# Layer 0 of a two-layer graph network: message units dealt anew, logits made turned, gathered rows turned by adding products

## Chip, cores and metric

One NeuronCore of a Trainium2 chip runs the whole program in one launch. The metric is device time in microseconds, the median of the runs; smaller is better.

## What is computed

6250 nodes of 160 features (64 scalars, 32 vectors of 3), 200000 edges sorted by destination, two graph layers with a normalization ahead of each. The change is in layer 0, an attention over edges. Cut to what matters here:

```python
msg_s = (s_n @ Ws_src)[src] + (s_n @ Ws_dst)[dst]            # 64 per edge
msg_v = (v_n . Wv_src)[src] + (v_n . Wv_dst)[dst]            # 32 x 3 per edge
w1 = rbf @ W_rbf                                             # 16 radial numbers per edge
m1_s, m1_v = _cg_tp(msg_s, msg_v, y0, y1, *w1)               # products with the edge's y
a = (m1_s @ W_alpha).reshape(e, H, 16)
a = sum(where(a > 0, a, 0.2 * a) * alpha_dot, axis=-1)       # 4 logits per edge
alpha = softmax of a over the edges of a destination
val_s, val_v = m1_s @ Ws_val, m1_v . Wv_val, gated by sigmoids
m2_s, m2_v = _cg_tp(val_s, val_v, y0, y1, *w2)
agg = segment_sum(alpha * (m2 . W_vlin), dst)
```

Everything is float32. `_cg_tp` multiplies scalars and vectors of the message with y0 and y1: plain, dot and cross products.

## The kernel before

The node tables `src_tab` and `dst_tab` (6250 rows of 160) are made first. Layer 0 then goes through 391 groups of 512 edges (4 tiles of 128). Layer 1 follows with its own loop and is not touched.

**One group** passes through these steps. POOL gathers 8 times 128 rows by indirect DMA (L727: `got_src`, `got_dst`), adds the two (L737, `msg`) and multiplies the radial numbers, laid out as 8 slots of 16 rows, with the y of the slot (L744, `edge`). PE turns `msg` by 8 transposes into two PSUM halves (L780: columns 0 to 127 and 32 to 159), ACT copies both to SBUF (L903). PE multiplies `edge` with `w_edge` (L774, `weigh`: four products of 64 rows, 512 wide, that give the edge weights of four blocks of 128 units), and DVE multiplies each of the four with a turned half (L1037, `blocks`). PE then makes the message per tile (L785): two products give `scalars` (160 columns: 64 values, 32 gates, 64 logit parts) and three give `vectors`. ACT takes tanh and relu (L946, L948). DVE makes the logits from the 64 parts (L1118 leaky, L1121 times `alpha_dot`, L1125 sum over 16) and ACT spreads each over 32 columns (L918). PE turns the spread logits (L798), DVE adds a mask and takes the highest (L1102, `top`), raises the running peak (L987 to L995), ACT takes the exponential (L958), PE turns the weights (L803), ACT copies them (L966). DVE makes the gated values (L1131 to L1141) and their products with y (L1048 to L1064), ACT a part of them (L907). PE sums products by weights (L809, 32 records), ACT holds the sums (L912), PE projects them (L818), and DVE adds them to the window of 32 destinations (L998, L1005). Where a group's destinations go past two blocks of 32, further windows run (`more`, L1019 and others).

**The order of work** is written out by hand: every engine has one `step(g)` that does the parts of groups g, g-1 and g-2 in a fixed order, with semaphores between engines, and buffers of two slots. PE's step is: edge weights of blocks 0 and 1 of g; sums of g-2; edge weights of blocks 2 and 3; projection of g-2; turn of the logits of g-1; messages of g (four scalar tiles, three vector tiles); turn of the weights of g-1; the last vector tile; turn of `msg` of g+1. DVE's step begins with blocks 0 and 1 of g and ends with the gated values of g. POOL's step adds and scales group g+2 and gathers group g+4. SP's queue loads `rbf`, y and the destination numbers, each after a wait on the step that frees the buffer.

Each f32 product on PE is two records of the trace, each transpose one.

Of the kernel before, what the change touches and what calls it, by code (L numbers as in the profile page):

```python
# [43 lines left out]
MSG_COLS = ((0, 160), (160, 288), (288, 384), (384, 544), (544, 672))  # L44
# [39 lines left out]
def program(nc, ctx, A, out):  # L84
# [36 lines left out]
    w_msg = sb0("w_msg", [P, 672])  # L121
# [3 lines left out]
    adot = sb0("adot", [P, HEADS * AS])  # L125
# [14 lines left out]
    with ExitStack() as sx:  # L140
# [11 lines left out]
        msg_scale = tmp("msg_scale", [P, 3])  # L152
# [7 lines left out]
        with nc.Block() as block:  # L160
            @block.sync
            def _(sp):
# [9 lines left out]
                put(adot[:], A["alpha_dot"].partition_broadcast(P))  # L172
# [7 lines left out]
                def edge_rows(half, k):  # L180
                    return slice(64 * half + NB * k, 64 * half + NB * k + NB)

                put(w_edge[edge_rows(0, 0), 0, 0:32], Wr[:, o_ss:o_ss + 32])
                put(w_edge[edge_rows(1, 0), 0, 0:32], Wr[:, o_sv:o_sv + 32])
                put(w_edge[edge_rows(0, 0), 1, 96:128], Wr[:, o_ss + 32:o_ss + 64])
                put(w_edge[edge_rows(1, 0), 1, 96:128], Wr[:, o_sv + 32:o_sv + 64])
                for j in range(3):
                    c = slice(32 * j, 32 * j + 32)
                    c1 = slice(32 * j + 32, 32 * j + 64)
                    put(w_edge[edge_rows(0, j + 1), 0, c1], Wr[:, o_vv0:o_vv0 + 32])  # L190
                    put(w_edge[edge_rows(1, (j + 1) % 3 + 1), 0, c1], Wr[:, o_vv1:o_vv1 + 32])
                    put(w_edge[edge_rows(0, 0), 1, c], Wr[:, o_vs:o_vs + 32])
                    put(w_edge[edge_rows(1, (j + 2) % 3 + 1), 1, c], Wr[:, o_vv1:o_vv1 + 32])

                Wa, Ws, Wv = A["W_alpha"], A["Ws_val"], A["Wv_val"]
                by_a, by_b, by_cv, by_cs, by_d = (c[0] for c in MSG_COLS)
                for first, rows, frm in [(by_a, slice(0, 32), slice(0, 32)), (by_cs, slice(96, 128), slice(32, 64))] + [
                        (by_a, slice(32 * j + 32, 32 * j + 64), slice(64, 96)) for j in range(3)]:
                    put(w_msg[rows, first:first + 64], Ws[frm, :])
                    put(w_msg[rows, first + 96:first + 160], Wa[frm, :])  # L200
                put(w_msg[0:32, by_b + 96:by_b + 128], Wv[0:32, :])
                put(w_msg[96:128, by_d + 96:by_d + 128], Wv[32:64, :])
                for j in range(3):
                    r, r1 = slice(32 * j, 32 * j + 32), slice(32 * j + 32, 32 * j + 64)
                    u, w = 32 * ((j + 2) % 3), 32 * ((j + 1) % 3)
                    put(w_msg[r1, by_b + u:by_b + u + 32], Wv[96:128, :])
                    put(w_msg[r, by_cv + 32 * j:by_cv + 32 * j + 32], Wv[64:96, :])
                    put(w_msg[r, by_d + w:by_d + w + 32], Wv[96:128, :])
                put(val_t[:, 0, 0:32], A["Ws_val_t"][:, 0:32])
                for j in range(3):  # L210
                    put(val_t[:, 0, 32 + 32 * j:64 + 32 * j], A["Ws_val_t"][:, 64:96])
# [59 lines left out]
            def _(dve):  # L271
                for t in (w_edge, w_msg, w_val, w_n0v, w_n1v, w_out, w_last, val_t):
                    last = dve.memset(t[:], 0.0)
# [4 lines left out]
                for r in range(0, P, 32):  # L278
                    dve.memset(msg_scale[r:r + 32, 0:1], R3 if r else 1.0)
                    dve.memset(msg_scale[r:r + 32, 1:2], R2 if r else 1.0)  # L280
                    last = dve.memset(msg_scale[r:r + 32, 2:3], -R2 if r < 96 else 1.0)
# [10 lines left out]
                dve.tensor_copy(w_msg[:, 64:96], psum[0][:, 0:32])  # L292
                chain.step(dve.tensor_copy(w_msg[96:128, 448:480], psum[0][96:128, 512:544]))
                for k, (c0, c1) in enumerate((MSG_COLS[0], MSG_COLS[1], MSG_COLS[4])):
                    dve.tensor_scalar(w_msg[:, c0:c1], w_msg[:, c0:c1], msg_scale[:, k:k + 1], None, ALU.mult)
# [218 lines left out]

def group_of(ap, g):

    return ap[g] if isinstance(g, int) else ap[bass.ds(g, 1)].squeeze(0)

def layer0(nc, ctx, A, K):
    (ident, iota_col, least_bc, idx_all, w_edge, w_msg, w_val, adot, psum, src_tab, dst_tab, peak, sums) = (K[n] for n in (  # L520
        "ident", "iota_col", "least_bc", "idx_all", "w_edge", "w_msg", "w_val", "adot", "psum", "src_tab", "dst_tab",
        "peak", "sums"))
    s = {n: ctx.enter_context(nc.semaphore("l0_" + n)) for n in (
        "edge0", "edge1", "edge_y0", "edge_y1", "dst0", "dst1", "got0", "got1", "indexed", "summed", "scaled",
        "turned", "turned_copied", "weighed", "block_done", "message", "message_s", "tanh", "scalars", "leaky", "vector",
        "gated", "logit", "logit_step", "logit_wide", "geometry", "product", "scaled_y", "sum_copied", "projected",
# [4 lines left out]
    with ExitStack() as sx:  # L531
# [12 lines left out]
        with ExitStack() as tx:  # L544
# [11 lines left out]
            with nc.Block() as block:  # L556
# [9 lines left out]
                def _(dve):  # L566
# [3 lines left out]
                    for i in range(2):  # L570
                        dve.memset(y8[i][64:96, :], 1.0)
                        dve.memset(product[i][:, :, 0, 96:97], 1.0)
                        dve.memset(product[i][:, :, 0, 97:P], 0.0)
# [1312 lines left out]
```

## Time and profile before

| | |
|---|---|
| runs | 8556.0 us median of 3 (8549.87 to 8561.03) |
| profiled execution | 8633.86 us, its span 8632.0 us |
| mean granted TensorE clock | 0.904 |
| busy, share of the span | PE 86%, PEld 67%, DVE 83%, ACT 39%, POOL 68% |
| layer 0, message products from first to last | 330.8 to 6122.3 us |

A busy share is the part of the span in which an engine had an instruction under way. The ends of PE's records are modelled; their starts are recorded. A row of the timeline joins instructions of one line that follow each other closely: start, time from the first start to the last end, engine, line, how many.

### The profile page before, as it was taken

The page shows a single profiled execution, that of the slowest core. Times are in us where ns is not written, and L with a number is a line of the kernel's source. Part 1 is how long each engine was busy: PE and PEld are TensorE (multiplying, and loading weights), DVE is VectorE, ACT ScalarE, POOL GpSimd, SP SyncE. Part 2 cuts the span into 40 slices and gives each one's busy share as a digit, 9 for nine tenths or more (in the row PEclk, how much of TensorE's full clock was granted, in tenths as well). Part 3 has the DMA queues.
Part 4 walks back from the last instruction along what each step waited for, and adds up shares of the span by engine and source line. Part 5 has one row for each costly group of instructions (what it writes and reads, how often), then busy time and mean ns, then how long its engine had stood idle before and what let it go on. Part 6 is the DMA issues. An engine that isn't in the chain of part 4 may idle for free. (4 is left out here: it accounts for less than half of the span.)

```text
span 8632.0 us, 227004 instructions
## 1 busy us (share of the span) xinstructions
PE 7425.0 (86%) x64208; PEld 5794.9 (67%) x64209; DVE 7147.6 (83%) x17670; ACT 3326.6 (39%) x8767; POOL 5905.0 (68%) x5894
## 2 busy tenths in 40 slices
PE   2589899999999999999999999888876777777777
PEld 1477777777777877788787887776654444444445
DVE  4688899999999999999999999776447888888885
ACT  1233344444444444444444444333223333333333
POOL 0588777777777777777777777655006777777772
PEclk8799999999999999999999999988657777777778
DMA  4344444444444444444444444332003333333331
GB/s 53 75 92 92 92 97 100 101 100 100 102 100 101 102 100 101 100 101 102 100 100 102 101 100 101 83 75 67 8 16 67 74 73 74 73 73 73 74 73 44
DMA packets 616628, 725.62 MB, mean 84 GB/s; under 512 B 284132, under 2 KB 390884, under 8 KB 616573
## 3 DMA queue, kind: packets, MB, share of 16 engines
q0 software_dynamic: 225408, 385.00, 20.8%
q1 hardware_dynamic: 391165, 339.92, 15.9%
q8 instruction: 30, 0.49, 0.0%
q14 instruction: 25, 0.20, 0.0%
HBM read 708.40 MB, written 16.06 MB: 84 GB/s over the span
## 5 line engine op out<-in xcount | busy, mean ns | idle before, releaser
L785 PE MATMUL bank_pair<-w_msg,blocks 128*128 128x160 f32 (+2 forms) x15640 | 2098.1, 290 | 169.0 <-DVE blocks L1037 143.8
L785 PEld LDWEIGHTS bank_pair<-w_msg,blocks 128*128 128x128 f32 x15640 | 1992.2, 194 | 260.8 <-DVE blocks L1037 260.8
L727 POOL DMA_INDIRECT got_src<-src_tab,idx x1564 | 1683.8, 1077 | 659.4 <-POOL idx L721 358.5
L727 POOL DMA_INDIRECT got_dst<-dst_tab,idx x1564 | 1526.7, 976 | 528.8 <-issue 507.2
L1518 POOL DMA_INDIRECT gotf<-f_tab,idx x1568 | 1512.9, 965 | 516.7 <-issue 387.9
L809 PEld LDWEIGHTS bank_pair<-weights_t,product 128*128 128x128 f32 x12896 | 1497.5, 195 | 309.3 <-issue 294.9
L809 PE MATMUL bank_pair<-weights_t,product 128*128 128x128 f32 x12896 | 1574.3, 281 | 8.9 <-ACT weights_t L939 8.2
L774 PE MATMUL bank_pair<-edge,w_edge 64*128 64x512 f32 x3128 | 884.8, 642 | 13.8 <-DVE blocks L1037 13.8
L946 ACT ACTIVATE rl<-bank_pair 128x256 f32<-128x256 f32 x391 | 149.8, 383 | 1838.2 <-PE bank_pair L785 1838.2
L1554 PE MATMUL bank_pair<-val,to_node 128*64 128x193 f32 x6272 | 834.2, 425 | 2.9 <-DVE total L1692 1.7
L1548 PE MATMUL bank_pair<-w_fc,hid 64*128 64x192 f32 x3136 | 446.2, 411 | 448.2 <-DVE val L1685 439.1
L1554 PEld LDWEIGHTS bank_pair<-val,to_node 128*64 128x64 f32 x6272 | 531.1, 175 | 316.2 <-issue 199.7
L1548 PEld LDWEIGHTS bank_pair<-w_fc,hid 64*128 64x128 f32 x3136 | 309.0, 226 | 626.4 <-issue 335.2
L1624 ACT ACTIVATE val<-pre,y_edge 128x160 f32<-128x160 f32 x1568 | 543.2, 417 | 464.2 <-DVE pre L1667 434.6
L907 ACT ACTIVATE product<-gated,y_edge 128x96 f32<-128x96 f32 x1564 | 458.1, 363 | 600.3 <-DVE gated L1141 600.1
L744 POOL TENSOR_TENSOR edge<-rbf,y 128x512 f32<-128x512 f32 x391 | 500.5, 1280 | 196.9 <-PE bank_pair L785 189.4
L737 POOL TENSOR_TENSOR msg<-got_src,got_dst 128x640 f32<-128x640 f32 x391 | 606.4, 1551 | 14.3 <-PE bank_pair L774 7.7
L1005 DVE SCALAR_TENSOR_TENSOR sums<-sums,factors,win_scaled 128x41 f32 x806 | 478.2, 633 | 93.0 <-DVE win_scaled L998 92.7
L1037 DVE TENSOR_TENSOR blocks<-bank_pair,turned_low 128x512 f32<-128x512 f32 x782 | 500.8, 680 | 33.4 <-PE bank_pair L774 28.7
L1037 DVE TENSOR_TENSOR blocks<-bank_pair,turned_high 128x512 f32<-128x512 f32 x782 | 502.2, 683 | 25.1 <-PE bank_pair L774 22.0
L1060 DVE TENSOR_TENSOR product<-gated,y_edge 128x1024 f32<-128x1024 f32 x391 | 476.8, 1220 | 0.0
L780 PE MATMUL bank_pair<-ident,msg 128*128 128x128 f32 x3128 | 406.5, 273 | 51.2 <-POOL msg L737 50.9
(286 smaller groups left out, 11990.8 us busy)
## 6 DMA issues: line engine op xcount, KB each, us to landing
rbf<-in_rbf SPq DMA_DIRECT2D x391, 256.0 KB
dst_bc<-in_dst_rows SPq DMA_DIRECT2D x391, 256.0 KB
y<-in_y SPq DMA_DIRECT2D x391, 128.0 KB
y<-in_y SPq DMA_DIRECT2D x391, 96.0 KB
gotf<-f_tab,idx POOLq DMA_INDIRECT x1568
got_src<-src_tab,idx POOLq DMA_INDIRECT x1564
got_dst<-dst_tab,idx POOLq DMA_INDIRECT x1564
rbf<-in_rbf SPq DMA_DIRECT2D x392, 32.0 KB
```

The lines of the kernel that those rows point to most:

```text
L727: pool.indirect_dma_start(out=buf[slot][:, t, :], out_offset=None, in_=table[:, :], in_offset=bass.IndirectOffsetOnAxis(ap=idx[slot][:, c: ...
L737: pool.tensor_tensor(msg[slot][:], got_src[slot][:], got_dst[slot][:], ALU.add).then_inc(s["summed"], 1)
L744: pool.tensor_tensor(edge[slot][:], rbf8[slot][:], y8[slot][:], ALU.mult).then_inc(s["scaled"], 1)
L774: nc.tensor.matmul(ebank[half], w_edge[r, pair, :], weigh.operand[r, :], start=True, stop=True).then_inc(s["weighed"], 1)
L785: return nc.tensor.matmul(to, blocks[rows, k, P * t:P * t + P], w_msg[rows, c0:c1], start=start, stop=stop)
L809: last = nc.tensor.matmul(sum_bank[:, P * b:P * b + P], product[slot][:, t, b, :], weights_t[:, t, :], start=t == 0, stop=t == TILES - 1)
L1005: last = dve.scalar_tensor_tensor(to, to, factors[:, n:n + 1], win_scaled[:, n, :], ALU.mult, ALU.add)
L1037: dve.tensor_tensor(blocks[:, k, :], ebank[k % 2], (turned_low, turned_high)[k // 2][:], ALU.mult).then_inc(s["block_done"], 1)
L1518: pool.indirect_dma_start(out=got[k][:, t, :], out_offset=None, in_=f_tab[:, :], in_offset=bass.IndirectOffsetOnAxis(ap=idx[k][:, t:t + 1] ...
L1548: last = nc.tensor.matmul(weights[k % 2][:, t, 0:192], hid[k % 2][r, P * (t % 2):P * (t % 2) + P], K["w_fc2"][r, :], start=True, stop=True)
L1554: last = nc.tensor.matmul(win[half][WIN * side:WIN * side + WIN, :], nodes, val[k][:, t, HALF1 * side:HALF1 * side + HALF1], start=start, ...
L1624: last = nc.scalar.activation(val[k][:, t, 0:D], pre[:, t, 0:D], ACT.Copy, scale=y_edge[k][:, t, 0:1])
```

## The change

1. The two gathered buffers are no longer added on POOL. For each tile and half, PE multiplies `got_src` with the identity and adds the product of `got_dst` with the identity in the same place of PSUM: 16 products for 8 transposes. The buffer `msg` and semaphore `summed` go. POOL gathers group g+3, after PE has turned the group that was in the buffer, where it gathered g+4 after the addition.
2. The units of the four blocks are dealt anew (`EDGE_SLOTS`, `w_edge`, `w_msg`, the y rows loaded by SP), so that a message tile takes four products instead of five, 128, 128, 96 and 64 wide.
3. The logit parts are not made with the message. PE makes them turned (`add_alpha`: the 64 columns of W_alpha as stationary operand, the blocks as moving one, two halves of the array for two halves of the edges). ACT takes the relu of them, DVE the leaky value (128 x 256), and PE multiplies with `spread`, which holds `alpha_dot` on 32 columns per head, in two products. The DVE steps L1121 and L1125 and ACT's L918 go.
4. ACT's tanh comes after its exponential, and its relu before the copies of the turned rows.

```diff
-MSG_COLS = ((0, 160), (160, 288), (288, 384), (384, 544), (544, 672))
+MSG_FIRST = (0, 192, 384, 448)
+MSG_ALL = 544
+MSG_C0, MSG_V, MSG_C1, MSG_C2, MSG_S = 0, 32, 64, 128, 160
+EDGE_SLOTS = ((0, 2, 3, ONE), (ONE, 0, 1, 3))
...
-        turn_low, turn_high = pT[:, 0:512], pT[:, 512:1024]
+        turn_low, turn_high = psum[0][:, 0:512], psum[3][:, 0:512]
+        message = psum[2][:].rearrange("p (t c) -> p t c", t=TILES)
+        alpha = psum[0][:, 512:768]
+        spread_out = psum[0][:].rearrange("p (b c) -> p b c", b=2)[:, :, 256:512]
...
-                    sp.dma_start(y8[slot][0:64, :], y[0:4, :].unsqueeze(1).broadcast_to([4, NB, GE])).then_inc(s[f"edge{slot}"], 16)
-                    sp.dma_start(y8[slot][80:128, :], y[1:4, :].unsqueeze(1).broadcast_to([3, NB, GE])).then_inc(s[f"edge{slot}"], 16)
+                    sp.dma_start(y8[slot][0:48, :], y[0:3, :].unsqueeze(1).broadcast_to([3, NB, GE])).then_inc(s[f"edge{slot}"], 16)
+                    sp.dma_start(y8[slot][80:128, :], y[3:6, :].unsqueeze(1).broadcast_to([3, NB, GE])).then_inc(s[f"edge{slot}"], 16)
...
-                    add_message(g + 2, slot, use + 1, False)
+                    other = 1 - slot
+                    further = not (isinstance(g, int) and g + 3 >= NG)
                     if further:
-                        take_idx(g + 4, slot)
-                        wait(s["summed"], g + 3)
-                        gather(slot, (0, 1))
-                    scale_edge(g + 2, slot, use + 1, False)
+                        wait(s[f"got{other}"], next_use(slot, use) * 128 + 128)
+                        take_idx(g + 3, other)
+                    if not (isinstance(g, int) and g + 2 >= NG):
+                        scale_edge(g + 2, slot, use + 1, False)
                     if further:
-                        gather(slot, (2, 3))
+                        wait(s["turned"], g * 2 + 4)
+                        wait(s["indexed"], g + 4)
+                        gather(other, range(TILES))
...
                     for t in range(TILES):
-                        last = nc.tensor.transpose(pT[:, 512 * half + P * t:512 * half + P * t + P], msg[slot][:, t, c], ident[:])
+                        to = (turn_low, turn_high)[half][:, P * t:P * t + P]
+                        nc.tensor.matmul(to, got_src[slot][:, t, c], ident[:], start=True, stop=False)
+                        last = nc.tensor.matmul(to, got_dst[slot][:, t, c], ident[:], start=False, stop=True)
...
+                def add_alpha(k, piece, start, stop):
+                    first = MSG_FIRST[piece] + 128
+                    for half in range(2):
+                        last = nc.tensor.matmul(alpha[64 * half:64 * half + 64, :], w_msg[:, first:first + 64],
+                                                blocks[:, k, 256 * half:256 * half + 256], start=start, stop=stop)
+                    return last
+
+                def message_tile(t):
+                    add_piece(t, 0, LOW_S, MSG_C2, MSG_S + 96, True, False)
+                    add_piece(t, 3, HIGH_S, MSG_C2, MSG_S + 96, False, True)
+                    add_piece(t, 2, HIGH_V, MSG_C0, MSG_C1 + 32, True, False)
+                    return add_piece(t, 1, LOW_V, MSG_V, MSG_C1 + 32, False, True)
 
                 def spread_logits(slot):
-                    for t in range(TILES):
-                        last = nc.tensor.transpose(turn_low[:, P * t:P * t + P], logits_wide[slot][:, t, :], ident[:])
+                    for half in range(2):
+                        rows = slice(64 * half, 64 * half + 64)
+                        last = nc.tensor.matmul(spread_out[:, half, :], spread[rows, :], leaky[slot][rows, :], start=True, stop=True)
...
                         for t in range(TILES):
-                            last = message_scalars(t)
-                        last.then_inc(s["message_s"], 1)
-                        for t in range(3):
-                            message_vectors(t)
+                            last = message_tile(t)
+                        last.then_inc(s["message"], 1)
+                        if mid:
+                            wait_apart(pe, s["top"], g, s["tick_p"])
+                        add_alpha(0, LOW_S, True, False)
+                        add_alpha(3, HIGH_S, False, True).then_inc(s["alpha"], 1)
                     if mid:
                         pe.wait_ge(s["weights"], g)
                         turn_weights().then_inc(s["weights_turned"], 1)
-                    if now:
-                        message_vectors(3).then_inc(s["message"], 1)
                     if now and not last_group(g):
-                        pe.wait_ge(s["summed"], g + 2)
+                        pe.wait_ge(s[f"got{other}"], next_use(slot, use) * 128 + 128)
...
-                        act.wait_ge(s["logit"], g)
-                        nc.scalar.activation(logits_wide[other][:].rearrange("p t (h n) -> p (t h) n", h=HEADS),
-                                             logits[:].unsqueeze(2).broadcast_to([P, TILES * HEADS, BLK]),
-                                             ACT.Copy).then_inc(s["logit_wide"], 1)
...
+                        if mid:
+                            act.wait_ge(s["leaky"], g)
+                        act.wait_ge(s["alpha"], g + 1)
+                        nc.scalar.activation(rl[:], alpha, ACT.Relu, scale=0.8).then_inc(s["relu"], 1)
...
-                            last = dve.scalar_tensor_tensor(lg[:, two, :], a, 0.2, rl[:, two, :], ALU.mult, ALU.add)
-                        last.then_inc(s["leaky"], 1)
-                        dve.wait_ge(s["leaky"], g + 1)
-                        dve.tensor_tensor(lg[:], lg[:], adot[:].unsqueeze(1).broadcast_to([P, TILES, 64]), ALU.mult).then_inc(s["logit_step"], 1)
-                        dve.wait_ge(s["logit_step"], g + 1)
-                        if mid:
-                            dve.wait_ge(s["logit_wide"], g)
-                        dve.tensor_reduce(logits[:], lg[:].rearrange("p t (h c) -> p (t h) c", h=HEADS), axis=AX.X,
-                                          op=ALU.add).then_inc(s["logit"], 1)
...
+                        dve.wait_ge(s["relu"], g + 1)
+                        dve.scalar_tensor_tensor(leaky[slot][:], alpha, 0.2, rl[:], ALU.mult, ALU.add).then_inc(s["leaky"], 1)
```

## Rows read from the trace of the kernel before

**Rows 1.** The page, busy time and share of the span, first line.
```profile
PE 7425.0 (86%) x64208; PEld 5794.9 (67%) x64209; DVE 7147.6 (83%) x17670; ACT 3326.6 (39%) x8767; POOL 5905.0 (68%) x5894
```

**Rows 2.** Busy time by stretch: length, engines (records), granted clock, DMA share, GB/s.
```profile
400.00:1600.00 1200.00, 1093.77 (x10173) 914.89 (x10171) 1074.03 (x2633) 488.76 (x1195) 952.49 (x883) 0.98 0.42 95
1600.00:4800.00 3200.00, 3066.19 (x29092) 2557.15 (x29092) 2951.14 (x7499) 1403.72 (x3411) 2500.59 (x2501) 1.00 0.43 101
```

**Rows 3.** Line L1019, the further windows: count, ns, first and last start.
```profile
L1019 DVE CUSTOM_DVE_ANT_0 near<-bank_pair,far_more x12: 691/692/693, 5555.3 to 6132.1; 128x512 f32<-128x512 f32 x12
```

**Rows 4.** Timeline of PE, one group in the steady stretch.
```profile
3000.38 0.63 PE L798 MATMUL bank_pair<-ident,logits_wide 128*128 128x128 f32 x4 [0.28 <-issue]
3001.09 4.45 PE L785 MATMUL bank_pair<-w_msg,blocks 128*128 128x160 f32 x34
3005.42 0.66 PE L803 MATMUL bank_pair<-ident,weights 128*128 128x128 f32 x4
3005.91 0.83 PE L785 MATMUL bank_pair<-w_msg,blocks 128*128 128x128 f32 x6
3006.59 1.04 PE L780 MATMUL bank_pair<-ident,msg 128*128 128x128 f32 x8
3007.55 1.13 PE L774 MATMUL bank_pair<-edge,w_edge 64*128 64x512 f32 x4
3008.61 3.84 PE L809 MATMUL bank_pair<-weights_t,product 128*128 128x128 f32 x32
3012.38 1.13 PE L774 MATMUL bank_pair<-edge,w_edge 64*128 64x512 f32 x4
...
3014.88 0.54 PE L785 MATMUL bank_pair<-w_msg,blocks 128*128 128x160 f32 x2
```

**Rows 5.** Timeline of all engines, 3000 to 3036 us: single rows.
```profile
3004.65 0.72 ACT L958 ACTIVATE weights<-near,small 128x512 f32<-128x512 f32 x1
...
3006.12 0.60 ACT L966 ACTIVATE weights_t<-bank_pair 128x512 f32<-128x512 f32 x1 [0.65 <-PE bank_pair L803]
...
3009.49 0.67 DVE L1141 TENSOR_TENSOR gated<-vec,gates 128x384 f32<-128x384 f32 x1
...
3013.54 1.29 DVE L1037 TENSOR_TENSOR blocks<-bank_pair,turned_high 128x512 f32<-128x512 f32 x2
...
3016.61 0.68 DVE L1102 CUSTOM_DVE_ANT_0 near<-bank_pair,far 128x512 f32<-128x512 f32 x1
...
3022.94 1.28 POOL L744 TENSOR_TENSOR edge<-rbf,y 128x512 f32<-128x512 f32 x1
3023.25 1.40 DVE L1141 TENSOR_TENSOR gated<-vec,gates 128x384 f32<-128x384 f32 x1
...
3029.19 4.45 PE L785 MATMUL bank_pair<-w_msg,blocks 128*128 128x160 f32 x34 [0.62 <-DVE blocks L1037]
```

**Rows 6.** Waits of PE, 2400 to 3200 us: total, times, longest.
```profile
PE bank_pair L785 <- DVE blocks L1037: 13.1, 21, 0.9
```

**Rows 7.** Timeline of PE in layer 1, the 128*64 form.
```profile
7004.85 1.53 PE L1554 MATMUL bank_pair<-val,to_node 128*64 128x193 f32 x16
```

**Rows 8.** Groups by line and form, 2400 to 3200 us: busy us, mean ns, idle before.
```profile
L727 POOL DMA_INDIRECT got_src<-src_tab,idx x227 | 240.9, 1061 | 95.2 <-POOL idx L721 51.4 <-issue 42.6 <-PE bank_pair L774 1.2
L727 POOL DMA_INDIRECT got_dst<-dst_tab,idx x228 | 216.6, 950 | 77.1 <-issue 73.5 <-PE bank_pair L774 3.7
L737 POOL TENSOR_TENSOR msg<-got_src,got_dst 128x640 f32<-128x640 f32 x57 | 88.4, 1551 | 1.0
...
L918 ACT ACTIVATE logits_wide<-logits 128x512 f32<-128x512 f32 x57 | 35.8, 629 | 0.0
...
L1118 DVE SCALAR_TENSOR_TENSOR lg<-bank_pair,rl 128x128 f32<-128x128 f32 x114 | 27.5, 283 | 0.0
L1121 DVE TENSOR_TENSOR lg<-lg,adot 128x256 f32<-128x256 f32 x57 | 26.3, 461 | 2.0
L1125 DVE TENSOR_REDUCE logits<-lg 128x16 f32<-128x256 f32 x57 | 23.9, 420 | 2.0
```

More of the change, by code:

```diff
@@ L171, in _ @@
                 put(idx_all[:], A["idx"].rearrange("g p c -> p g c"))
-                put(adot[:], A["alpha_dot"].partition_broadcast(P))
+                for half in range(2):
+                    for h in range(HEADS):
+                        r = 64 * half + AS * h
+                        put(spread[r:r + AS, BLK * h:BLK * h + BLK], A["alpha_rows"][AS * h:AS * h + AS, :])
                 put(gam_s[:], A["gamma_s"].partition_broadcast(P))
@@ L195, in _ @@
-                Wa, Ws, Wv = A["W_alpha"], A["Ws_val"], A["Wv_val"]
[L196 to L208, printed above, removed]
+                def put_edge(half, pair, part, harmonic, col):
+                    first = 64 * half + NB * EDGE_SLOTS[half].index(harmonic)
+                    put(w_edge[first:first + NB, pair, 32 * part:32 * part + 32], Wr[:, col:col + 32])
@@ new lines, in put_vector @@
+                def put_vector(piece, part, at, frm):
+                    first = MSG_FIRST[piece] + at
+                    put(w_msg[32 * part:32 * part + 32, first:first + 32], Wv[frm, :])
+                s_low, s_high, dot = slice(0, 32), slice(32, 64), slice(64, 96)
+                own, crossed = slice(64, 96), slice(96, 128)
+                put_scalar(LOW_S, 0, s_low)
+                put_vector(LOW_S, 1, 0, crossed)
+                put_scalar(LOW_S, 2, dot)
+                put_vector(LOW_S, 3, 0, own)
@@ L277, in _ @@
                     dve.memset(fac4[r:r + n, b:b + 1], 0.5 * factor)
[L278 to L281, printed above, removed]
+                for piece, by_part in ((LOW_S, (1.0, R2, R3, 1.0)), (HIGH_S, (R3, -R2, R3, 1.0)),
+                                       (LOW_V, (1.0, -R2, 1.0, R2)), (HIGH_V, (1.0, R2, -R2, 1.0))):
+                    for part, by in enumerate(by_part):
+                        last = dve.memset(msg_scale[32 * part:32 * part + 32, piece:piece + 1], by)
                 last.then_inc(s_scale, 1)
@@ L730, in gather @@
                             ).then_inc(s[f"got{slot}"], 16)
-                def add_message(g, slot, use, first):
-                    wait(s[f"got{slot}"], use * 128 + 128)
-                    if not first:
-                        wait(s["turned"], g * 2 - 2)
-                        wait(s["weighed"], g * 4 - 5)
-                    pool.tensor_tensor(msg[slot][:], got_src[slot][:], got_dst[slot][:], ALU.add).then_inc(s["summed"], 1)
                 def scale_edge(g, slot, use, first):
```

171 lines of the change are left out of this document (89 added, 82 removed).

## The prediction, made before the changed kernel ran

> **What bounds the kernel now.** First the page's busy shares: PE 86%, DVE 83%, POOL 68% of 8632.0 us [rows 1]; two engines are close together, so the share alone decides nothing. Next the busy time by stage. Layer 0 holds 391 groups of 512 edges, and a group issues 128 PE records (8 edge weights, 8 turns, 40 message products, 4 logit turns, 4 weight turns, 32 sums, 32 projections). Dividing the PE records of a stretch by 128 gives its groups: 79.5 between 400 and 1600 us, 15.09 us each; 227.3 between 1600 and 4800 us, 14.08 us each. There PE is busy 3066 of 3200 us and DVE 2951, that is 13.49 and 12.98 us per group, at a granted clock of 1.00 [rows 2]. What is left of layer 0 is 391 - 79.5 - 227.3 = 84.2 groups, and 12 extra windows near its end [rows 3].
>
> Then one group on PE in order of time [rows 4]. From one message stage (3001.09) to the next (3014.88) are 13.79 us, and they are full: messages 4.33, weight turn 0.49, last message tile 0.68, row turns 0.96, edge weights 1.06, sums 3.77, then 2.50 from the second edge weights to the next messages. The only hole of size is before the messages, in the last 2.50: 1.1 us of edge weights, then DVE's two block products of 1.29 us, beside which PE projects and turns logits, then waits some 0.1 to 0.3 us [rows 4, 5]. The groups of 14.4 us come from DVE: where POOL's edge product (1.28 us) runs beside it, the gating at L1141 takes 1.40 us instead of 0.67, and PE then waits 0.62 us for blocks instead of about nothing [rows 5]. Over 800 us these waits of PE sum to 13.1 us only [rows 6]. So PE's own work sets the period, and DVE, about 0.8 us lower, adds the rest.
>
> **The change, part by part, per group.**
> PE, row turns. Eight transposes (one record each, 0.96 us) become sixteen ordinary f32 products, two for each turned tile. Every ordinary f32 product in the trace is two records: 32 for the 16 products of the sums. So 8 records become 32. The nearest price is six message records of the same 128-wide stationary operand, 0.68 us from start to start or 0.113 each; the 32 of the sums give 3.77/32 = 0.118 with the change of shape before and after [rows 4]. I take 0.113, since the weight turn before has the same shape: 3.62, at most 3.78. Added: 2.66.
> By the Trainium skill, "TensorE: Matmul & The Clock Gate", section Terms, the transpose mode is four times faster for f32; a product would then cost 4 x 0.12 = 0.48, the sixteen 7.7 us. The trace prices an ordinary product at 0.23 against 0.12 for a transpose, so the measurement goes into the sum.
>
> PE, messages. Twenty products (40 records, 4.33 + 0.68 = 5.01 us) become sixteen (32 records). Their moving widths fall to 128, 128, 96 and 64, but the six records just used are 128, 96 and 128 wide and keep 0.113 on the mean, so I give a width below 128 no gain. Between 32 x 0.113 = 3.62 and 32 x 0.118 = 3.77; I take 3.77, because the stage follows one of another shape, as the sums do. Saved: 1.24.
>
> PE, logits. New: four products of 64 columns, 256 wide, eight records, on two halves of the array. The nearest row is layer 1's 128*64 form: sixteen records of 193 in 1.53 us [rows 7], which is eight pairs side by side at 0.19; 256 wide, four pairs take 4 x 0.19 x 256/193 = 1.01. That includes the run-out of the last pair, some 0.4 by the two records that take 0.54 alone at 3014.88 [rows 4]; without it 0.75. I take 1.00. Would the halves go one after the other, 2.0.
>
> PE, spreading. Four transposes become two paired products (256 wide): by the 512-wide pairs, 1.06/2 = 0.53, against 0.71 now up to the next stage, wait included [rows 4]. It lies in the 2.50 that edge weights and DVE's blocks fill, so it costs nothing; without that cover it would be at most 0.1.
>
> PE sum: 1.06 + 3.77 + 2.50 + 3.77 + 1.00 + 0.49 + 3.62 = 16.21 us; bounds 15.8 (messages 3.62, logits 0.75) and 16.4.
>
> DVE loses two L1118 of 283 ns, L1121 461 and L1125 420, 1.45 us, and gains one product of 256 elements from PSUM, about the 0.46 of L1121: 1.0 less [rows 8]. POOL loses L737, 1.55 us; ACT loses L918, 0.63 [rows 8]. None of these lies on a path that PE does not already cover, so I count them as nothing directly. What they do is end the stalls: DVE at 12 us in a period of 16.2 has 4 us to spare, and a gating stretched by 0.7 no longer reaches PE.
> The lock between DVE and POOL is also what the Trainium skill says in "SBUF — State Buffer" (the shared port pair): the later of the two blocks for the whole instruction. L1141's 1.40 us agrees; without L737 one of POOL's two such operations is left.
>
> New waits. POOL now waits for PE's turn of a group before it gathers into the same buffer; eight gathers, the index copy and the edge product are queued behind it. A gather occupies POOL 1.06 or 0.95 us and 0.3 of gap [rows 8], so eight are 10.4 and POOL's round about 13 us, inside 16.2; the rows are needed two periods later, so nobody waits. SP's edge loads wait for that edge product, two groups ahead: covered likewise. PE's logit products wait for `top`: counted from the first edge weights the messages run from 7.3 to 11.1, and `top` comes some 2.4 after their start (3016.61 + 0.68 against 3014.88), at 9.7: covered by 1.4. The weight turn comes at 12.1; ACT's exponential ended 4.3 us after the messages' start (3005.37 against 3001.09), at 11.6: covered by 0.5, the smallest cover. The second half of the row turn needs the weights copied, 0.60 us after the weight turn, so about 13.3, and starts at 14.4 [rows 4, 5]. ACT's relu stands ahead of the copies of the turned rows, and waits for `alpha`, done at 12.1, two microseconds before the first turned half: covered. SP's `y` load is 32 KB smaller, which nothing waits for.
>
> **Sum.** 79.5 x (16.21 - 15.09) + 227.3 x (16.21 - 14.08) + 84.2 x 2.13, the rest at the quiet pace with its 12 windows unchanged: 89 + 484 + 179 = 752 us more. The profiled execution takes 8633.86 us around its span of 8632.0; it would become 9386. The runs' median is 8556.0, 78 us lower, and the difference is carried to it: 8556 + 752 = 9308.
>
> **Rivals.**
> A, the stalls stay: PE keeps waiting for DVE as now, and only PE's own 2.42 us is added to each mean period: 391 x 2.42 = 946, giving 9500. For it: the short cover of the weight turn. Against it: DVE's 4 us of slack.
> B, the logit halves run one after the other: 1.0 more, 391 us, 9700. Against it: the pairs of layer 1.
> C, DVE is the real bound, and PE's full row is an appearance of modelled ends: the period follows DVE, from 12.98 to about 11.7 (1.0 of work and 0.3 of stretch less), 1.3 x 391 = 508 us less, 8048, faster. This decides only if PE's 152 records fit into 13 us, under 0.085 each; no 128-wide record in [rows 4] starts under 0.11 after the last, and these are starts, not modelled ends.
> D, the turn products run like transposes, one record each: 16 x 0.113 = 1.81, period 14.4, 41 us more, 8600. Against it: all products in [rows 4].
> E, a product against the identity costs four transposes of 0.12: 7.7 us for 3.62, 1600 us more than the sum, 10900. Against it: the 0.118 of the sums.
> That is the rule of the Trainium skill weighed above.
>
> **Numbers.** My forecast has 0.76, and its own range is 9150 to 9390 by the bounds of PE's sum. A has 0.08, B 0.05, C 0.03, D 0.02, E 0.01, and 0.05 is for what I do not see. The range takes in A and cuts the lowest corner: 9180 to 9520. A measurement of this kernel can tell about 0.2%, 17 us. Faster: C, 0.03; the same: 0.02, from the unseen; slower: 0.95.
>
> **What would show it.** Right: a period near 16.2 us in 1600 to 4800, PE busy over 95%, 152 records a group, the turn near 3.6 us in 32 records, messages near 3.7, logit products near 1.0 in pairs, DVE near 75%, and blocks still the one wait before messages. Wrong: a turn stage of half that, PE waiting for DVE or ACT ahead of the weight turn, logit records starting 0.2 us apart instead of in pairs, or a granted clock under 1.00 in the steady stretch.

## The result and the profile after

The changed kernel takes 9382.99 us (median of 8 runs, 9379.91 to 9388.35) against 8558.96 us for the kernel before (8 runs, 8549.87 to 8570.77): a ratio of 1.0963, 95% interval 1.0951 to 1.0975. Slower, as forecast, and inside the range; 75 us above the predicted 9308. Span against span the forecast is nearer still: 9383.5 after, 8632.0 before, a difference of 751.5 us where the sum said 752. Where the 75 us come from is told below. One execution in the experiments, the profiled one of run 7 (8709.83 us), fell into a slower state with a lower granted clock, and no time or row of it is used.

First the page's busy line of the changed kernel, which answers to [rows 1]:

```profile
PE 8360.7 (89%) x73592; PEld 6497.6 (69%) x73593; DVE 6665.9 (71%) x16505; ACT 3077.6 (33%) x8376; POOL 5483.8 (58%) x5503
```

DVE fell by 12 points of the span and POOL by 10, and PE took 9384 records more, which is 391 groups times 24. Then the busy time by stretch, which answers to [rows 2] and has its columns:

```profile
400.00:1600.00 1200.00, 1179.37 (x11248) 969.93 (x11247) 879.94 (x2220) 408.70 (x1036) 749.32 (x741) 1.00 0.38 86
1600.00:4800.00 3200.00, 3145.07 (x29986) 2586.90 (x29985) 2338.30 (x5925) 1089.52 (x2762) 2006.15 (x1975) 1.00 0.34 86
```

A group now has 152 PE records (128 less 8 messages and 4 logit turns, plus 24 of the turn, 8 logits and 4 spreading). Both rows give the same pace: 1200/(11248/152) = 16.22 us and 3200/(29986/152) = 16.22. PE is busy for 98% of them. So the early stretch, which was the slow one in [rows 2], has the pace of the rest now.

One group on PE in order of time, which answers to [rows 4]:

```profile
3003.48 1.13 PE L804 MATMUL bank_pair<-edge,w_edge 64*128 64x512 f32 x4
3004.54 3.84 PE L847 MATMUL bank_pair<-weights_t,product 128*128 128x128 f32 x32
3008.31 1.13 PE L804 MATMUL bank_pair<-edge,w_edge 64*128 64x512 f32 x4
3009.37 0.46 PE L856 MATMUL bank_pair<-w_val,held 128*32 128x41 f32 x32
3010.06 0.70 PE L836 MATMUL bank_pair<-leaky,spread 64*128 64x256 f32 x4 [0.23 <-issue]
3010.81 3.79 PE L817 MATMUL bank_pair<-w_msg,blocks 128*128 128x128 f32 x32
3014.53 1.08 PE L823 MATMUL bank_pair<-blocks,w_msg 128*64 128x256 f32 x8
3015.54 0.66 PE L841 MATMUL bank_pair<-ident,weights 128*128 128x128 f32 x4
3016.03 0.39 PE L811 MATMUL bank_pair<-ident,got_src 128*128 128x128 f32 x2
3016.26 0.39 PE L812 MATMUL bank_pair<-ident,got_dst 128*128 128x128 f32 x2
...
3019.70 1.13 PE L804 MATMUL bank_pair<-edge,w_edge 64*128 64x512 f32 x4
```

From edge weights to edge weights 16.22 us, and no stage waits for another engine. The 16 pairs of turn records run from 3016.03 to 3019.70, 3.67 us, two records to a product and 0.22 to 0.23 us from one product to the next. What waits now are the other engines (waits, 2400 to 3200 us: total, times, longest):

```profile
POOL got_src L762 <- PE bank_pair L812: 177.6, 50, 3.9
...
DVE blocks L1073 <- PE bank_pair L804: 151.2, 99, 2.3
...
PEld bank_pair L856 <- ACT held L949: 37.1, 49, 0.8
...
PEld bank_pair L817 <- DVE blocks L1073: 22.0, 49, 0.5
```

POOL stands 3.6 us in each of the 50 groups before it may gather again, and DVE 1.5 us in each block stage. On the other side two of PE's weight loads wait in every group, beside matmuls that still run: that for the messages 0.45 us for DVE's blocks, and that for the projection 0.76 us for ACT's copy of the sums.

### The profile page after: what moved, and what is told of

It reads as the page before. It is cut to its first block and busy times, and to the rows that moved or that the text cites. A ratio compares the mean times of both kernels' runs of the same rounds, so it can differ in the third digit from the quotient of the medians.

```text
span 9383.5 us, 242484 instructions
## 1 busy us (share of the span) xinstructions
PE 8360.7 (89%) x73592; PEld 6497.6 (69%) x73593; DVE 6665.9 (71%) x16505; ACT 3077.6 (33%) x8376; POOL 5483.8 (58%) x5503
## 5 line engine op out<-in xcount | busy, mean ns | idle before, releaser
L762 POOL DMA_INDIRECT got_src<-src_tab,idx x1564 | 1528.9, 978 | 1748.2 <-PE bank_pair L812 1388.5
L817 PEld LDWEIGHTS bank_pair<-w_msg,blocks 128*128 128x128 f32 x12512 | 1436.7, 193 | 178.5 <-DVE blocks L1073 173.8
L817 PE MATMUL bank_pair<-w_msg,blocks 128*128 128x128 f32 (+1 forms) x12512 | 1490.4, 278 | 20.2 <-DVE blocks L1073 3.2
L811 PE MATMUL bank_pair<-ident,got_src 128*128 128x128 f32 x6256 | 1210.8, 275 | 42.8 <-DMA got_dst<-dst_tab,idx 42.8
L812 PE MATMUL bank_pair<-ident,got_dst 128*128 128x128 f32 x6256 | 1210.4, 275 | 0.0
L772 POOL TENSOR_TENSOR edge<-rbf,y 128x512 f32<-128x512 f32 x391 | 855.2, 2187 | 275.7 <-PE bank_pair L817 275.7
L811 PEld LDWEIGHTS bank_pair<-ident,got_src 128*128 128x128 f32 x6256 | 950.2, 192 | 43.7 <-DMA got_dst<-dst_tab,idx 43.3
L812 PEld LDWEIGHTS bank_pair<-ident,got_dst 128*128 128x128 f32 x6256 | 950.6, 192 | 0.0
L981 ACT ACTIVATE weights<-near,small 128x512 f32<-128x512 f32 x391 | 282.2, 722 | 1971.4 <-DVE small L1025 1971.4
L949 ACT ACTIVATE held<-bank_pair 128x512 f32<-128x512 f32 x403 | 240.6, 597 | 1316.6 <-PE bank_pair L847 1316.6
```

The source lines that it names most:

```text
L762: pool.indirect_dma_start(out=buf[slot][:, t, :], out_offset=None, in_=table[:, :], in_offset=bass.IndirectOffsetOnAxis(ap=idx[slot][:, c: ...
L772: pool.tensor_tensor(edge[slot][:], rbf8[slot][:], y8[slot][:], ALU.mult).then_inc(s["scaled"], 1)
L811: nc.tensor.matmul(to, got_src[slot][:, t, c], ident[:], start=True, stop=False)
L812: last = nc.tensor.matmul(to, got_dst[slot][:, t, c], ident[:], start=False, stop=True)
L817: return nc.tensor.matmul(message[:, t, c0:c1], blocks[:, k, P * t:P * t + P], w_msg[:, first:first + c1 - c0], start=start, stop=stop)
```

## The experiments

The leading theory was that PE's own sum sets the changed kernel's period. Its rivals were a price of the turn other than two records a product, and DVE or POOL as what really binds one kernel or the other. Periods below are the length of the steady stretch (1600 to 4800 us) over its PE records divided by the records of a group.

**1. The turn products alone**, in the kernel before (old dealing, old logits), with POOL's addition gone and its order that of the changed kernel.

```diff
-    add_message(g + 2, slot, use + 1, False)
...
-    last = nc.tensor.transpose(pT[:, 512 * half + P * t:512 * half + P * t + P], msg[slot][:, t, c], ident[:])
+    to = pT[:, 512 * half + P * t:512 * half + P * t + P]
+    nc.tensor.matmul(to, got_src[slot][:, t, c], ident[:], start=True, stop=False)
+    last = nc.tensor.matmul(to, got_dst[slot][:, t, c], ident[:], start=False, stop=True)
```

> The kernel before with the first part alone: no addition on POOL, sixteen turn products, POOL's order of the changed kernel; units and logits as before. Theory (PE): 13.79 us less 0.96 plus 3.77 gives 16.60 us a group; 2829 us outside the groups, some 212 for the further windows, 391 x 16.60 = 6491: about 9530. Rival (the dealing and the logits are what makes the changed kernel slower): little over the kernel before, under 8900.

Measured: 9467.18 us, ratio 1.1065 (1.1046 to 1.1084), 152 records a group; 63 us under the expectation, which priced the turn at 3.77. Busy time in the steady stretch:

```profile
1600.00:4800.00 3200.00, 3131.40 (x29533) 2719.74 (x29532) 2481.93 (x6418) 1198.89 (x2917) 1795.48 (x1944) 1.00 0.33 86
```

3200/(29533/152) = 16.47, against 13.79 for a full group before: the products cost 2.68 us (the prediction added 2.66). Dealing and turned logits together then give back 16.47 - 16.22 = 0.25. This part alone carries all of the loss.

**2. One product instead of two**, in the changed kernel; the destinations' rows are left out of the message.

```diff
-    nc.tensor.matmul(to, got_src[slot][:, t, c], ident[:], start=True, stop=False)
-    last = nc.tensor.matmul(to, got_dst[slot][:, t, c], ident[:], start=False, stop=True)
+    last = nc.tensor.matmul(to, got_src[slot][:, t, c], ident[:], start=True, stop=True)
```

> The changed kernel with one product a turned tile: the rows of the destinations are gathered but left out of the message. Theory (PE, 0.113 a record): 16 records fewer, 1.81 us less, a period of 14.41 us, 391 x 1.81 = 708 under 9383, about 8675. Rival (the accumulating second product costs something else than the first, by the switch of the stationary operand's buffer): the saving is under 1.4 or over 2.2 us.

Measured: 8711.56 us, ratio 1.0183 (1.0166 to 1.0201), 136 records a group.

```profile
1600.00:4800.00 3200.00, 3138.11 (x30031) 2513.16 (x30030) 2568.91 (x6622) 1210.75 (x3090) 2309.56 (x2208) 1.00 0.38 96
```

3200/(30031/136) = 14.49. Eight products fewer take 1.73 us off, 0.216 each, 0.108 a record, where 0.113 was taken. So the price of a product holds with products added (run 1) and with products taken away.

**3. A transpose instead of two products**, in the changed kernel: the turn goes back to eight records, and the destinations' rows are again left out.

```diff
-    nc.tensor.matmul(to, got_src[slot][:, t, c], ident[:], start=True, stop=False)
-    last = nc.tensor.matmul(to, got_dst[slot][:, t, c], ident[:], start=False, stop=True)
+    last = nc.tensor.transpose(to, got_src[slot][:, t, c], ident[:])
```

> The changed kernel with one transpose a turned tile of the source rows alone: the destinations' rows are gathered but left out of the message, nothing is added on POOL. Theory (PE is still the bound): 13.41 us a group, about 8285, and PE without waits but the one before the messages. Rival (a floor shows: DVE at 11.9 us with its waits, or POOL's round of 13 us that starts after the turn): a period over 13.6, with PE waiting for blocks, or for the gathered rows.

Measured: 8514.98 us, ratio 0.9954 (0.9937 to 0.9971); the period is 3200/(29290/128) = 13.99, the same in nearly every group, and not 13.41. PE in order of time:

```profile
3007.49 1.08 PE L822 MATMUL bank_pair<-blocks,w_msg 128*64 128x256 f32 x8
3008.50 0.66 PE L840 MATMUL bank_pair<-ident,weights 128*128 128x128 f32 x4
3008.99 0.60 PE L811 MATMUL bank_pair<-ident,got_src 128*128 128x128 f32 x4
3009.84 0.66 PE L811 MATMUL bank_pair<-ident,got_src 128*128 128x128 f32 x4 [0.25 <-ACT weights_t L996]
3010.43 1.13 PE L804 MATMUL bank_pair<-edge,w_edge 64*128 64x512 f32 x4
```

The turn takes 3010.43 - 3008.99 = 1.44 us where it took 0.96 in [rows 4]. Its second half waits until ACT has copied the turned weights. In the kernel before the last message tile (0.68 us) stood between weight turn and row turn and covered that copy; the new order of stages takes this cover away, and the long turn of the changed kernel hid that. So the other two parts of the change are worth 5.01 - 4.73 = 0.28 us for messages and logits, less 0.48 of lost cover: a loss of 0.20 once the turn is short.

**4. The addition back on POOL**, with eight transposes, in the changed kernel; dealing and logits stay.

```diff
+    pool.tensor_tensor(msg[slot][:], got_src[slot][:], got_dst[slot][:], ALU.add).then_inc(s["summed"], 1)
...
-    nc.tensor.matmul(to, got_src[slot][:, t, c], ident[:], start=True, stop=False)
-    last = nc.tensor.matmul(to, got_dst[slot][:, t, c], ident[:], start=False, stop=True)
+    last = nc.tensor.transpose(to, msg[slot][:, t, c], ident[:])
```

> The changed kernel with its first part undone: POOL adds the gathered rows again (the order of POOL's work is that of the kernel before), PE turns the sum by eight transposes; the units dealt anew and the turned logits stay. Theory (PE's own work sets the period): 16.22 us less the 3.77 of the turn stage plus the 0.96 of the transposes gives 13.41 us a group; 391 x 2.81 = 1100 us under the changed kernel's 9383, about 8285, and up to 8400 where DVE, then some 12 us busy a group, still makes PE wait as it did before (0.3 us a group). Rival (DVE and POOL's lock set the period once POOL adds again): the period stays at 14.1 as in the kernel before, about 8555.

Measured: 8611.01 us, ratio 1.0066 (1.0048 to 1.0085): a miss, 51 us above the kernel before, slower than run 3, outside the theory's band and above the rival's 8555 as well. The period is 3200/(28932/128) = 14.16, while the fastest groups take 13.99, PE's sum with the lost cover. What is seen to be longer is DVE's work beside POOL's. DVE in order of time:

```profile
3003.97 2.04 DVE L1170 TENSOR_TENSOR gated<-vec,gates 128x384 f32<-128x384 f32 x1
...
3011.35 1.40 DVE L1046 SCALAR_TENSOR_TENSOR sums<-sums,factors,win_scaled 128x41 f32 x2 [0.23 <-DVE win_scaled L1039]
```

and on POOL at the same times:

```profile
3004.31 1.27 POOL L781 TENSOR_TENSOR edge<-rbf,y 128x512 f32<-128x512 f32 x1
...
3010.96 1.54 POOL L774 TENSOR_TENSOR msg<-got_src,got_dst 128x640 f32<-128x640 f32 x1
```

Gating ends at 3006.01, just after POOL's edge product (3005.58), and the two sums at 3012.75, just after POOL's addition (3012.50). In the changed kernel the same gating takes 0.56 us and the same two sums 0.43. What PE waits for in 2400 to 3200 us (total, times, longest):

```profile
PE bank_pair L823 <- DVE blocks L1079: 3.3, 9, 0.4
PE bank_pair L847 <- ACT weights L987: 3.2, 6, 0.7
```

The second wait is for ACT's exponential, which follows DVE's peak. Both together are 0.11 us a group of the 0.17 above 13.99; that the stretches are what makes DVE late is argued from the order of time. All this raised a question that the prediction had answered too quickly: what bound the kernel before?

**5. The kernel before, profiled once more**, unchanged.

> The kernel before, unchanged, profiled once more: its profiled execution took 78 us more than the median of its runs, and its groups between 400 and 1600 us took 15.09 us each against 14.08 later. If that early stretch comes and goes from one execution to the next, the groups there are now nearer to 14.1 (or elsewhere slow), and the profiled time differs from 8634 by tens of us. If it belongs to the kernel (the data of the first groups), the stretch is again at 15.1 and the time within 10 us of 8634.

Measured: one time of 8560.87 us. Busy time by stretch:

```profile
400.00:1600.00 1200.00, 1146.98 (x10873) 956.72 (x10870) 1107.17 (x2805) 523.44 (x1272) 938.16 (x937) 1.00 0.45 101
1600.00:4800.00 3200.00, 3066.48 (x29114) 2556.72 (x29113) 2951.08 (x7502) 1403.21 (x3409) 2500.37 (x2502) 1.00 0.43 101
```

The early stretch has 14.13 us a group here and 15.09 in [rows 2]; the steady one has 14.07 in both to 0.01. The slow early stretch comes and goes from one execution to the next, and it is the 8633.86 - 8560.87 = 73 us between the two profiled executions. The traces show where they differ. Waits from 400 to 1100 us in the execution of [rows 2] (total, times, longest):

```profile
PE bank_pair L785 <- DVE blocks L1037: 49.3, 40, 2.4
...
DVE far L1076 <- DMA dst_bc<-in_dst_rows: 30.7, 31, 2.3
```

In run 5 the first of these is 13.6 us in 21 groups, and the second, DVE's wait for the load of the destination numbers, doesn't occur. The gathers took 1.14 and 1.15 us on the mean there, against 1.06 and 0.95 in run 5, and the granted clock was 0.97 against 1.00. Which of these comes first, and why, isn't settled.

**6. One gather of eight left out**, in the kernel before.

```diff
     for c in range(2 * TILES):
+        if c == 2 * TILES - 1 and not whole:
+            continue
```

> The kernel before with seven gathers a group instead of eight: the destination rows of the fourth tile are gathered for the first group only and stay as they are, so the message of that tile is wrong. POOL's additions, and with them its lock with DVE, stay as they were. Theory P (POOL's own round, which waits for nothing in the steady stretch, sets the 14.08 us of the kernel before): the round falls by 1.25, PE's dense 13.79 takes over, 391 x 0.29 = 113 less, about 8445. Rival D (DVE, stretched beside POOL's two additions, makes PE wait): the steady period stays at 14.0 to 14.1, over 8530.

Measured: 8525.09 us, ratio 0.9973 (0.9959 to 0.9987): between the two. More than half of the groups come down to 13.77, which is what they would do if POOL had been the bound; the mean stays at 13.98, as a quarter of the groups take 14.0 and more, 6 of 229 even 17 to 19 us. POOL's own rows (groups by line and form, 2400 to 3200 us):

```profile
L729 POOL DMA_INDIRECT got_src<-src_tab,idx x230 | 294.1, 1279 | 96.6 <-POOL idx L721 52.3 <-issue 43.8 <-PE bank_pair L776 0.3
L729 POOL DMA_INDIRECT got_dst<-dst_tab,idx x172 | 163.3, 949 | 62.5 <-issue 60.7 <-PE bank_pair L787 1.8
```

The gathers that are left grow: got_src from 1061 ns [rows 8] to 1279, 230 x 0.218 = 50 us, so most of what 57 gathers of 0.95 and their gaps of 0.30 saved in this window, 71 us, comes back. The run leaves open whether POOL binds, and led to taking work from POOL in another way.

**7. The second half of the turn later**, in the kernel of run 4: behind the next group's first edge weights, where ACT's copy has long been done.

```diff
+    if late:
+        pe.wait_ge(s["weights_copied"], g - 1)
+    if mid:
+        turn_message(slot, 1)
...
-    if mid:
-        pe.wait_ge(s["weights_copied"], g)
-    turn_message(other, 1)
```

> The kernel of the run with the addition back on POOL, and the second half of the row turn moved behind the next group's first edge weights, so that it doesn't wait for ACT's copy of the weights. PE's dense work falls from 13.99 to about 13.5 us. Theory P (POOL's round sets the period as soon as POOL adds): the steady period stays at 14.0 to 14.1, about 8590 in all. Rival (PE's own work with its waits is the bound): 13.55, about 8390.

Measured: 8574.11 us, the median of five executions (8560.23 to 8585.63), ratio 1.0034 (1.002 to 1.0048). PE's sum is 13.48 in this order (run 8 shows it), and the time did not follow: 0.51 us a group less on PE is worth 200 us, and 37 came (10 of them lie between the two medians of the kernel before, 8559.79 measured beside run 4 and 8549.66 beside this one). So with the addition on POOL, PE's own sum was not the bound; whether POOL was, or DVE beside it, this run doesn't tell.

**8. The addition on DVE**, in the kernel of run 7, put into the time in which DVE waits for the second edge weights. POOL gathers in the changed kernel's order, and its edge product no longer waits for `message`.

```diff
-    pool.tensor_tensor(msg[slot][:], got_src[slot][:], got_dst[slot][:], ALU.add).then_inc(s["summed"], 1)
...
-    wait(s["message"], g - 1)
...
+    dve.wait_ge(s[f"got{slot}"], use * 128 + 128)
+    dve.tensor_tensor(msg[slot][:], got_src[slot][:], got_dst[slot][:], ALU.add).then_inc(s["summed"], 1)
```

> As the run before this one, with the addition on DVE in the hole before the third block (0.8 us), and POOL's edge product allowed as soon as its buffer is free, which puts it beside DVE's products from PSUM. POOL's round falls to about 12.2 us, PE's stays at 13.5, DVE's rises to some 13.1 without lock. Theory (each engine's own work sets the period, the largest wins): 13.5 to 13.6, about 8340, under both kernels. Rival (the lock between DVE and POOL costs wherever the edge product lies): DVE at 14 and more, a period of 13.9 to 14.2, over 8480.

Measured: 8313.91 us, ratio 0.9726 (0.971 to 0.9742), faster than both kernels: 236 us below the 8549.66 of the kernel before measured beside it. The steady stretch:

```profile
1600.00:4800.00 3200.00, 3132.88 (x30403) 2450.02 (x30403) 2765.40 (x7358) 1284.26 (x3323) 2525.84 (x2374) 1.00 0.42 103
```

3200/(30403/128) = 13.47 us, and 9 groups of 10 lie between 13.47 and 13.48. PE in order of time shows the turn in two halves, neither behind a wait:

```profile
3011.20 1.08 PE L822 MATMUL bank_pair<-blocks,w_msg 128*64 128x256 f32 x8
3012.21 0.66 PE L840 MATMUL bank_pair<-ident,weights 128*128 128x128 f32 x4
3012.71 0.60 PE L811 MATMUL bank_pair<-ident,msg 128*128 128x128 f32 x4
3013.24 1.13 PE L804 MATMUL bank_pair<-edge,w_edge 64*128 64x512 f32 x4
3014.30 0.66 PE L811 MATMUL bank_pair<-ident,msg 128*128 128x128 f32 x4
3014.79 3.74 PE L846 MATMUL bank_pair<-weights_t,product 128*128 128x128 f32 x32
```

and DVE's addition takes half of what it took on POOL, with time left before the blocks:

```profile
3004.74 0.81 DVE L1078 TENSOR_TENSOR msg<-got_src,got_dst 128x640 f32<-128x640 f32 x1
...
3006.14 1.29 DVE L1073 TENSOR_TENSOR blocks<-bank_pair,turned_high 128x512 f32<-128x512 f32 x2 [0.59 <-PE bank_pair L804]
```

**9. The addition on DVE in the kernel before**, with POOL's order of run 8; dealing, logits and turn as before. The edit is that of run 8, on the kernel before; the later half turn of run 7 is not in it.

> The kernel before (its units, its logits, its transposes) with the addition moved from POOL to DVE and POOL's order as in the run with the addition on DVE. Theory (once POOL adds nothing, the largest engine's own work sets the period, here PE's dense 13.79 us): 3040 us outside the groups and 391 x 13.80 = 5396, about 8435; the dealing and the turned logits are then worth the rest down to 8314, some 0.3 us a group. Rival (the gain came from the dealing and the turned logits, which take 1.0 us of work from DVE): with DVE's old work and 0.8 us more the stalls stay, 14.1 and more, over 8540.

Measured: 8473.94 us, ratio 0.9935 (0.9919 to 0.9952), 53 us below the 8526.79 of the kernel before measured beside it; period 3200/(29405/128) = 13.93. Between theory and rival. PE in order of time:

```profile
3006.28 4.45 PE L783 MATMUL bank_pair<-w_msg,blocks 128*128 128x160 f32 x34 [0.41 <-DVE blocks L1035]
...
3020.05 4.45 PE L783 MATMUL bank_pair<-w_msg,blocks 128*128 128x160 f32 x34
```

From messages to messages these are 13.77 us, PE's own sum; the group ahead of the first row had the wait of 0.41. In the window from 2400 to 3200 us 28 of 57 groups have it: DVE, with the addition on top of the old logit steps, is late with its blocks. So of the 0.6 us that run 8 gains on a mean group of 14.08, 0.15 come from the addition's place and POOL's order alone, and some 0.45 need the new dealing, the turned logits and the later half turn as well.

**10. The wait on `message` back** before POOL's edge product, in the kernel of run 8.

```diff
+    wait(s["message"], g - 1)
```

> The run with the addition on DVE, with POOL's edge product held back again until PE has made the message of the group two before, where it falls beside DVE's products from SBUF. DVE is stretched by 1.0 to 1.3 us a group, from 11.7 to some 12.9. Theory (below PE's 13.48 a stretched DVE costs nothing, or little where it holds up a block): 13.5 to 13.7, 8315 to 8395. Rival (the place of the edge product is what made that run fast): 13.9 and more, over 8475.

Measured: 8405.59 us, ratio 0.9858 (0.9841 to 0.9874), a little above the expected band; period 3200/(29913/128) = 13.69. Groups by line and form, 2400 to 3200 us:

```profile
L1104 DVE TENSOR_TENSOR product<-product,along 128x128 f32<-128x128 f32 x58 | 55.0, 948 | 0.0
...
L773 POOL TENSOR_TENSOR edge<-rbf,y 128x512 f32<-128x512 f32 x58 | 105.8, 1824 | 15.7 <-PE bank_pair L817 15.7
```

and the waits of the same window:

```profile
PE bank_pair L817 <- DVE blocks L1074: 14.5, 36, 0.7
```

The wait puts the edge product beside DVE's products. The 128x128 product then takes 0.95 us on the mean where run 8 has 0.29, the edge product 1.82 where it has 1.27, and 0.22 us a group are lost: PE waits for DVE's blocks 36 times, 14.5 us in all, 0.25 a group, where run 8 has 2 such waits and 0.4 us.

## Why the prediction was right, and where it was off

**The terms of PE's sum held.** By the timeline of after: turn 3.67 us (3.62 taken), messages from 3010.81 to 3014.53, 3.72 (3.77), logits 1.01 (1.00), weight turn 0.49 (0.49), edge weights, sums and the stretch to the messages 1.06, 3.77 and 2.50 as before. The period is 16.22 us against 16.21. Runs 1 and 2 show the turn's price besides: run 2 changes the number of its records alone, run 1 with POOL's addition and order.

**Spreading at nothing** held: two paired products, 3010.06 to 3010.81, lie beside DVE's blocks as the transposes did, and the 2.50 is unchanged.

**The stalls went**, as said of rival A: DVE at 73% of the steady stretch waits for PE instead. A gating stretched by POOL has all but gone too (the mean is 0.61 us in 2400 to 3200 us); the edge product now meets another instruction (timelines of POOL and DVE in the changed kernel)

```profile
3014.78 2.07 POOL L772 TENSOR_TENSOR edge<-rbf,y 128x512 f32<-128x512 f32 x1 [0.24 <-PE bank_pair L817]
...
3015.64 1.36 DVE L1099 TENSOR_TENSOR product<-product,along 128x128 f32<-128x128 f32 x1
...
3018.56 0.56 DVE L1164 TENSOR_TENSOR gated<-vec,gates 128x384 f32<-128x384 f32 x1
```

and the 1.1 us by which the product is stretched are covered: no wait of PE's names it.

**The new waits** stayed covered, the shortest one (weight turn behind ACT's exponential) too: the weight turn at 3015.54 follows the logits without a hole.

**Rivals.** B falls by the logits' 1.01 us in eight records. D and E fall by run 2's 0.216 us for a product (D's 41 us should read 44, 752 - 391 x 1.81; nothing hangs on it). The Trainium skill, "TensorE: Matmul & The Clock Gate", section Terms, calls the transpose mode four times faster for FP32, by which a product would cost as much as four transposes; here a transpose takes 0.96/8 = 0.12 us of its stage and a product 3.67/16 = 0.23, so the ratio is 1.9 and the measurement decides. C falls by the flat period: DVE has 27% of the stretch to spare.

**The term that was mis-sized** is the last step of the sum, "the runs' median is 8556.0, 78 us lower, and the difference is carried to it". The 89 us for 400 to 1600 us were worked out against groups of 15.09 us. Run 5 shows that the early stretch of that one execution was itself nearly all of the 78 us, 79.5 x (15.09 - 14.13) = 76. Run 5 has 14.13 there, and its 8560.87 us lies among the eight times behind the median, so against the median the changed kernel loses 2.1 us on each of those groups too. Against the median all 391 groups go from 14.08 to 16.22, 391 x 2.14 = 837 us; measured are 9382.99 - 8558.96 = 824, which is within 0.2% of the time. The 752 were right only against the slow early stretch of the profiled execution.

**A reason that was incomplete** is "PE's own work sets the period, and DVE adds the rest", said of the kernel before. It cost the forecast nothing, since PE became the bound by 2.4 us. But POOL was level with it. Its groups in the window of [rows 8] are the three rows there and these two (groups by line and form, kernel before):

```profile
L744 POOL TENSOR_TENSOR edge<-rbf,y 128x512 f32<-128x512 f32 x57 | 73.0, 1280 | 1.1
L721 POOL COPY idx<-idx_all 128x8 int32 x56 | 10.8, 193 | 0.0
```

Together POOL is busy for 629.7 us and idle for 174.4, of which only 4.9 are put down to another engine: its five kinds of work and the gaps at its own issues fill the 800 us. Where gathers above 0.95 us hide a wait, that is 227 x 0.11 = 25 us at most, so its round is 13.6 to 14.0 us, beside 13.79 for PE. Runs 7 and 8 show what follows: with the addition on POOL a cut of 0.51 us on PE brought almost nothing, and without it PE's sum of 13.48 is reached once the edge product is free of its wait too (13.69 with the wait, run 10). Whether POOL's length or its stretching of DVE counts for more is not separated; run 6, meant for that, came out between, and run 10 prices one such meeting at 0.22 us. That a full row on POOL is not yet a bound is seen in run 8: there POOL is busy for 79% of the steady stretch (2525.84 of 3200 us) with the addition gone, because about one gather in eight takes some 2 us, and the period is PE's all the same. So "level" rests on runs 7 and 8 more than on the row.

The prediction counted POOL's 1.55 us and DVE's 1.0 as worth nothing directly. With the PE products they replaced, that was so. The idea of sparing POOL an addition was worth something; PE was the wrong engine to give it to. DVE does it in 0.81 us, PE in 2.68 beyond its eight transposes.

As a check of the whole account, what stands around the groups is 9383 - 391 x 16.22 = 3041 us in the changed kernel. With it, 13.48 gives 8312 for run 8 (8313.91 measured), 13.99 gives 8511 for run 3 (8514.98), and 14.49 gives 8707 for run 2 (8711.56); runs 1, 9 and 10 come out 12 to 14 us beside what was measured.

## What to carry to other kernels

Count records from start to start in the timeline of the engine that you load, and compare their sum with the mean period: here it gave the new period to 0.01 us. Before carrying a difference from a profiled execution to a median, find the stretch that makes the two differ, and price it at the pace of the other executions. An engine at 78% busy may have no slack: add the gaps at its own issues, look whether any other engine is named among its waits, and test it by taking work away; then move work from it to an engine that stands waiting at that moment.

## What the runs showed of the hardware that was not expected

- In the changed kernel, where DVE and POOL both wait for PE, the period repeats: 16.22 us in the early stretch and the steady one alike, in a kernel whose predecessor has groups of 13.79 and of 14.4 us.
- A short DVE instruction can take the length of POOL's: the 128x128 product took 0.28 us alone and 1.36 beside the edge product, and the gating 0.56 and 2.04. POOL's instruction grows as well, from 1.27 us to 2.07 in the changed kernel and to 1.82 on the mean in run 10. The Trainium skill has this in "SBUF — State Buffer", section "SBUF: two separate sides" (the shared port pair: whichever of the two starts first has it for its whole instruction). The rows of the changed kernel agree; in run 4 the gating starts 0.34 us before the edge product by the profile, and is still the one that ends late, so the start in a row doesn't tell who waits.
- Gathers don't keep their 0.95 us. Single ones grew to over 2 us: in run 6, in the slow early stretch that run 5 doesn't have, and, without harm to the period, in run 8 (timeline of POOL in run 8):

```profile
3010.31 0.95 POOL L763 DMA_INDIRECT got_src<-src_tab,idx  x1 [0.30 <-issue]
3011.56 2.40 POOL L763 DMA_INDIRECT got_dst<-dst_tab,idx  x1 [0.30 <-issue]
```

What a long gather waits for was not tried.
